# Edge keys as one row, loaded onto all partitions, in place of rows spread by matmuls

**Trace summary.** The page is one execution under the profiler, slowest core; times in us unless marked ns, Lnnn a source line. Parts: engine busy times, 40 slices in busy tenths (PEclk is TensorE's granted clock), DMA queues, the critical chain, the costliest instruction groups (busy, mean ns, idle before and its releaser), DMA issues. The chain is left out here.

```text
span 4285.5 us, 52165 instructions
## 1 busy us (share of the span) xinstructions
PE 3890.9 (91%) x18567; PEld 3195.5 (75%) x18567; DVE 2581.2 (60%) x3763; ACT 1414.9 (33%) x1444; POOL 1564.6 (37%) x614
## 2 busy tenths in 40 slices
PE   5999599999999999995999996997996998997899
PEld 3667588887888888883888884886885776776787
DVE  6998687887887887865444443554443333333544
ACT  1111466665665666652222221001112222222100
POOL 0466798997988888202333330000000000000000
PEclk8999899999999999996999998998998998999999
DMA  8665645236254647544232326884224666764322
GB/s 246 100 70 64 120 79 98 50 70 119 43 98 79 124 89 139 128 89 137 83 91 78 91 70 181 237 237 133 86 86 106 116 109 133 118 111 96 105 85 68
DMA packets 518830, 467.12 MB, mean 109 GB/s; under 512 B 371741, under 2 KB 422043, under 8 KB 516647
## 3 DMA queue, kind: packets, MB, share of 16 engines
q1 hardware_dynamic: 341846, 463.66, 44.9%
q0 software_dynamic: 176800, 1.07, 4.8%
HBM read 341.14 MB, written 122.53 MB: 108 GB/s over the span
## 5 line engine op out<-in xcount | busy, mean ns | idle before, releaser
L1343 POOL DMA_INDIRECT counts<-gat_add,gat_cell x425 | 1306.6, 3074 | 431.3 <-issue 273.4
L1416 PE MATMUL gat_acc<-gat_xp,gat_flipped 125*125 125x257 f32 x5000 | 1231.3, 383 | 3.1 <-ACT gat_flipped L1001 2.1
L1416 PEld LDWEIGHTS gat_acc<-gat_xp,gat_flipped 125*125 125x125 f32 x5000 | 884.9, 190 | 109.0 <-ACT gat_flipped L1001 3.6
L1001 ACT ACTIVATE gat_flipped<-gat_turned 125x375 f32<-125x375 f32 (+1 forms) x800 | 372.8, 494 | 515.3 <-PE gat_turned L1404 515.3
L1404 PEld LDWEIGHTS gat_turned<-ident,gat_wt 125*125 125x125 f32 x2500 | 401.1, 190 | 148.9 <-DVE gat_wt L1263 57.7
L1404 PE MATMUL gat_turned<-ident,gat_wt 125*125 125x125 f32 x2500 | 408.0, 275 | 96.0 <-DVE gat_wt L1263 96.0
L1256 DVE SCALAR_TENSOR_TENSOR gat_wt<-gat_wt 125x3125 f32<-125x3125 f32 x100 | 341.5, 3415 | 112.0 <-ACT gat_wt L989 111.9
L444 POOL TENSOR_TENSOR exp_x_rstd<-exp_x_var,exp_x_minus_half 125x1 f32<-125x1 f32 x25 | 13.6, 542 | 987.4 <-DVE exp_x_var L426 987.4
L1845 PE MATMUL prop_acc<-prop_hh,prop_c_hi 125*125 125x512 f32 x1250 | 311.0, 405 | 67.1 <-ACT prop_hh L1785 55.7
L1263 DVE TENSOR_TENSOR gat_wt<-gat_wt,gat_cnt 125x1625 f32<-125x1625 f32 x200 | 347.7, 1780 | 6.5 <-ACT gat_wt L995 6.5
L1241 DVE CUSTOM_DVE_ANT_0 gat_wt<-gat_srow,gat_gone 125x3125 f32<-125x3125 f32 x100 | 341.1, 3411 | 7.6 <-DMA gat_srow<-score_rows 1.3
(11 more groups left out here) (209 smaller groups left out, 5754.2 us busy)
## 6 DMA issues: line engine op xcount, KB each, us to landing
gat_cnt<-counts SPq DMA_DIRECT2D x50, 683.6 KB
prop_cnt<-counts SPq DMA_DIRECT2D x50, 683.6 KB
gat_xp<-xp SPq DMA_DIRECT2D x15, 1456.0 KB
gat_xp<-xp SPq DMA_DIRECT2D x15, 1344.0 KB
gat_srow<-score_rows SPq DMA_DIRECT2D x14, 1367.2 KB
val_cnt<-counts SPq DMA_DIRECT2D x25, 683.6 KB
counts<-gat_eye SPq DMA_DIRECT2D x5, 2735.2 KB
gat_x<-in_x SPq DMA_DIRECT2D x25, 448.0 KB
```

Of the source, the lines that this page charges most:

```text
L1001: nc.scalar.activation(flipped[:, c % BUFS, 0:CHUNKS[c], :], turned[0:P, c % BUFS, 0:CHUNKS[c], 0:P], ACT.Copy).then_inc(chunk_flipped, 1)
L1343: nc.gpsimd.indirect_dma_start(counts, bass.IndirectOffsetOnAxis(cell[:, q:q + 1], 0), add[:, q:q + 1], None, compute_op=ALU.add).then_inc ...
L1416: last = nc.tensor.matmul(acc[0:P, j, 0:C + 1], flipped[:, c % BUFS, b - START[c], :], xps[j][:, b, :], start=(b == 0), stop=(b == NB - 1))
```

**Starting point.**

| What | Value |
|---|---|
| timed runs, median (lowest to highest) | 4287.07 us (4282.19 to 4294.26) |
| profiled execution, its own time | 4287.29 us |
| its span in the trace | 4285.5 us |
| TensorE busy | 3890.9 us (91%) |
| VectorE busy | 2581.2 us (60%) |
| ScalarE busy | 1414.9 us (33%) |
| GpSimd busy | 1564.6 us (37%) |
| first and last compare start | 62.8 us, 398.7 us |
| start to start on VectorE, with the read of the accumulator | compare 0.40 us, score operation (two operands from SBUF, 256 elements) 0.35 us |
| a tile of the projection | about 15 us with compares, about 11 us in the last three, which have none |
| an eye store of four blocks | 2735.2 KB and 317.5 KB in two issues |
| spread matmuls | 107, median 487 ns |
| moved from and to HBM | 341.14 MB read, 122.53 MB written |

**Task.**

```python
def _L0_gnn_ref(x, edge_index, W, att_src, att_dst, bias):
    N, H, C = 3125, 4, 256
    xp = (x @ W).reshape(N, H, C)
    a_src = jnp.einsum('nhc,hc->nh', xp, att_src)
    a_dst = jnp.einsum('nhc,hc->nh', xp, att_dst)
    ...
    e = jax.nn.leaky_relu(a_src[src] + a_dst[dst], 0.2)
    m = jax.ops.segment_max(e, dst, num_segments=N)
    ee = jnp.exp(e - m[dst])
    z = jax.ops.segment_sum(ee, dst, num_segments=N)
    msgs = xp[src] * (ee / z[dst])[:, :, None]
    out = jax.ops.segment_sum(msgs, dst, num_segments=N)
    return jax.nn.relu(out.reshape(N, H * C) + bias)
...
x = x + _L0_gnn_ref(_layernorm(x), edge_index, ...)
```

**Patch.** The keys, which were already computed for other uses, are stored to DRAM as one row of 53125 numbers. Each tile of them is then loaded onto all 125 partitions by a DMA that reads the same row for every partition. VectorE compares straight from that tile in SBUF. The two converted copies of the edge ends, the pair, the spread matmuls and their two PSUM banks are gone. A buffer of keys is loaded again once the compares of its last tile are done, where it was once its spread matmuls were done.

```diff
-        ends_sb = sb("ends_sb", [2, 2, LINES, PART_E], F32R)
+        keys_sb = sb("keys_sb", [P, 2, LINES, PART_E], F32)
...
-                def store_ends(row, values):
-                    sp.dma_start(ends[row, 0:packed].rearrange("(c r p) -> r c p", c=FULL, p=P), values[:, 0:FULL, :].bitcast(F32)
-                                 ).then_inc(ends_stored, 16)
...
+                def store_keys():
+                    sp.dma_start(ends[0:packed].rearrange("(c r p) -> r c p", c=FULL, p=P), key_rm[:, 0:FULL, :]
+                                 ).then_inc(keys_stored, 16)
...
-                def load_ends(t):
-                    reach(sp, rows_made, (t - 1) * TILE_B)
+                def load_keys(t):
+                    reach(sp, compared, (t - 1) * TILE_W)
                     for s in range(LINES):
                         first = LINE_Q[s] * P + t * PART_E
                         n = min(PART_E, (LINE_Q[s] + LINE_G[s]) * P - first)
-                        sp.dma_start(ends_sb[:, t % 2, s, 0:n].bitcast(F32), ends[:, first:first + n]
-                                     ).then_inc(ends_in[t % 2], 16)
+                        rows_dma(sp, keys_sb[:, t % 2, s, 0:n], ends[first:first + n].partition_broadcast(P), keys_in[t % 2])
...
-                sp.wait_ge(ends_made, 4)
-                store_ends(0, dst_r)
-                store_ends(1, src_r)
+                sp.wait_ge(keys_made, 4)
+                store_keys()
...
-                sp.wait_ge(ends_stored, 64)
-                load_ends(0)
-                load_ends(1)
+                sp.wait_ge(keys_stored, 32)
+                load_keys(0)
+                load_keys(1)
...
                 def compare(n):
                     bank, s = n // LINES, n % LINES
-                    off = s * WE
-                    dve.wait_ge(rows_made, bank + 1)
+                    t, off = bank // TILE_B, (bank % TILE_B) * WE
+                    if n % TILE_W == 0:
+                        dve.wait_ge(keys_in[t % 2], LINES * ROWS_SEM * (t // 2 + 1))
...
-                            out=equal[:, q % 4, 0:size], in0=rows_ps[0:P, bank % 2, off:off + size], scalar=key[:, q:q + 1],
+                            out=equal[:, q % 4, 0:size], in0=keys_sb[:, t % 2, s, off:off + size], scalar=key[:, q:q + 1],
...
-                def spread(i):
-                    t, off = i // TILE_B, (i % TILE_B) * WE
-                    pe.wait_ge(ends_in[t % 2], LINES * 16 * (t // 2 + 1))
-                    reach(pe, compared, LINES * (i - 1))
-                    nc.tensor.matmul(rows_ps[0:P, i % 2, 0:LINES * WE].rearrange("p (s n) -> p s n", s=LINES), pair[:, :],
-                                     ends_sb[:, t % 2, :, off:off + WE], start=True, stop=True).then_inc(rows_made, 1)
...
-                                if number == 24 * (t == 0) + every * spread_now and spread_now < len(banks):
-                                    spread(banks[spread_now])
-                                    spread_now += 1
```

More of the change, by code:

```diff
@@ L628, in gat @@
         meet_i = sb("meet_i", [1, 1], F32)
-        pair = sb("pair", [2, P], F32R)
-        pair_f = sb("pair_f", [2, P], F32)
         key = sb("key", [P, COLS], F32)
@@ L639, in gat @@
         dst_i = sb2("dst_i", [128, 4, P], I32)
-        src_r = sb2("src_r", [128, 4, P], F32R)
-        dst_r = sb2("dst_r", [128, 4, P], F32R)
         setup.close()
@@ L660, in gat @@
         flat = project.enter_context(nc.psum_tensor("gat_flat", [128, KC, 128], F32))
-        rows_ps = project.enter_context(nc.psum_tensor("gat_rows_ps", [128, 2, 512], F32))
         acc_p = project.enter_context(nc.psum_tensor("gat_acc_p", [128, 2, D], F32))
@@ L687, in gat @@
         edges_in = own("edges_in")
-        ends_made = own("ends_made")
-        ends_stored = own("ends_stored")
-        ends_in = [own("ends_in0"), own("ends_in1")]
+        keys_stored = own("keys_stored")
+        keys_in = [own("keys_in0"), own("keys_in1")]
         far_set = own("far_set")
@@ L709, in gat @@
         weight_made = own("weight_made")
-        pair_set = own("pair_set")
-        pair_made = own("pair_made")
         slot_cast = own("slot_cast")
         shift_set = own("shift_set")
-        rows_made = own("rows_made")
         compared = own("compared")
@@ L797, in edges @@
                                  ).then_inc(edges_in, 16)
-                def store_ends(row, values):
-                    sp.dma_start(ends[row, 0:packed].rearrange("(c r p) -> r c p", c=FULL, p=P), values[:, 0:FULL, :].bitcast(F32)
-                                 ).then_inc(ends_stored, 16)
-                    sp.dma_start(ends[row, packed:EDGES].rearrange("(r p) -> r p", p=P), values[0:REST, FULL, :].bitcast(F32)
-                                 ).then_inc(ends_stored, 16)
+                def store_keys():
+                    sp.dma_start(ends[0:packed].rearrange("(c r p) -> r c p", c=FULL, p=P), key_rm[:, 0:FULL, :]
+                                 ).then_inc(keys_stored, 16)
+                    sp.dma_start(ends[packed:EDGES].rearrange("(r p) -> r p", p=P), key_rm[0:REST, FULL, :]
+                                 ).then_inc(keys_stored, 16)
                 def store_eye(part):
@@ L869, in _ @@
                     if t + 2 < TILES_E:
-                        load_ends(t + 2)
+                        load_keys(t + 2)
                 def load_counts(v):
@@ L876, in load_counts @@
                         sp.wait_ge(compared, WINDOWS)
-                        sp.wait_ge(rows_made, BANKS)
                         sp.wait_ge(cells_made, TILES_E)
@@ L1140, in _ @@
                 nc.vector.memset(key_rm[:, FULL, :], FAR).then_inc(far_set, 1)
-                nc.vector.memset(pair_f[:, :], 1.0).then_inc(pair_set, 1)
-                dve.wait_ge(pair_set, 1)
-                nc.vector.memset(pair_f[0:1, :], PITCH).then_inc(pair_set, 1)
                 nc.vector.memset(eye[:, :], 0).then_inc(eye_set, 1)
@@ L1149, in _ @@
                     nc.vector.memset(tile[:, (BANKS - 2) * LINES * WG:COLS], 0.0).then_inc(cleared, 1)
-                dve.wait_ge(pair_set, 2)
-                nc.vector.tensor_copy(pair[:, :], pair_f[:, :]).then_inc(pair_made, 1)
                 take_moments(0)
@@ L1155, in _ @@
                 for rows, cs in ((slice(0, 128), slice(0, FULL)), (slice(0, REST), slice(FULL, FULL + 1))):
-                    nc.vector.tensor_copy(dst_r[rows, cs, :], dst_i[rows, cs, :]).then_inc(ends_made, 1)
-                    nc.vector.tensor_copy(src_r[rows, cs, :], src_i[rows, cs, :]).then_inc(ends_made, 1)
                     nc.vector.scalar_tensor_tensor(out=key_rm[rows, cs, :], in0=dst_i[rows, cs, :], scalar=PITCH,
@@ L1355, in turn_flat @@
                     last.then_inc(flattened, 1)
-                def spread(i):
-                    t, off = i // TILE_B, (i % TILE_B) * WE
-                    pe.wait_ge(ends_in[t % 2], LINES * 16 * (t // 2 + 1))
-                    reach(pe, compared, LINES * (i - 1))
-                    nc.tensor.matmul(rows_ps[0:P, i % 2, 0:LINES * WE].rearrange("p (s n) -> p s n", s=LINES), pair[:, :],
-                                     ends_sb[:, t % 2, :, off:off + WE], start=True, stop=True).then_inc(rows_made, 1)
                 def project_tile(t):
                     b = t % 2
-                    banks = list(banks_of(t))
                     pe.wait_ge(x_hi_made, t + 1)
@@ L1369, in project_tile @@
                     reach(pe, evicted, 2 * (t - 1))
-                    number, spread_now, every = 0, 0, 5 if t == 0 else 10
                     for h in range(D // HALF):
@@ L1376, in project_tile @@
                             for m, (left, right) in enumerate(((x_hi, w_hi), (x_hi, w_lo), (x_lo, w_hi))):
-                                if number == 24 * (t == 0) + every * spread_now and spread_now < len(banks):
-                                    spread(banks[spread_now])
-                                    spread_now += 1
                                 last = nc.tensor.matmul(acc_p[0:P, b, span], left[:, b, c, :], right[:, c, span],
                                                         start=(c == 0 and m == 0), stop=(c == KC - 1 and m == 2))
-                                number += 1
                     last.then_inc(multiplied, 1)
@@ L1392, in _ @@
                 pe.wait_ge(key_copied, 6)
-                pe.wait_ge(pair_made, 1)
                 for t in range(NB):
@@ L1957, in scratch @@
             return nc.dram_tensor(name, shape, dt).ap()
-        ends = scratch("ends", (2, EDGES))
+        ends = scratch("ends", (EDGES,))
         lows = scratch("lows", (2, 4 * 128))
```

**Forecast.** VectorE was taken to set the projection's pace, busy 49.2 us of each 50. Terms -7.7 + 4.5 + 7 + 3 = +7 us, less 1 to 2 us for compares, led to 4293 us, 8 in 10 between 4275 and 4312.

**After the run.** Slower: a run takes 2.0% more time than it did.

| | before | after |
|---|---|---|
| timed runs, median (lowest to highest) | 4289.38 us (4282.19 to 4294.26) | 4374.93 us (4369.07 to 4389.95) |
| ratio | | 1.0205, 95% interval 1.0182 to 1.0228 |
| span of the profiled execution | 4285.5 us | 4370.3 us |

The page of the kernel after, cut: the span, the busy times by engine, and the DMA queues (packets, MB, share of 16 engines' span).

A forecast was written before the change was run, and what follows sets the result against it.

The forecast's parts named there:

- the scatters on GpSimd start later, but they have slack: GpSimd's scatters during the projection: a later start was expected to add nothing to the time.
- 1.25 MB in 15 us add only 82 GB/s: Key tile loads after the last eye store: the added DMA rate was expected to leave nothing waiting.
- the late tiles: Start of the projection: key tiles delayed by size and eye stores, +7 us in sum after 7.7 us of saved waits.
- the 4.5 us that I had put on it: First compare of the projection: expected to slip by the 4.5 us that loading a 1.25 MB key tile takes.
- 7 and 3 us on two tiles: Projection start: third key tile about 7 us late behind an eye store, the fourth some 3 us late.
- 7.7 us of waits for spread rows: Start of the projection: VectorE's waits for spread rows, apart from 9.4 us before the first compare, were to go.
- the compare: VectorE in the projection: reading SBUF instead of PSUM was expected to save at most 2 us over 425 compares.
- the other way out that I had named: Projection compares cost what the score operation does, 0.35 us instead of 0.40: 21 us back, about 4268 us; faster overall 0.17.
- TensorE: Projection: taking the spread matmuls off TensorE was expected to pay only where VectorE waits for them.

**Why the prediction was wrong.**

I forecast 4293 us (4275 to 4312), no clear change. Measured were 4374.93 us against 4289.38 us, ratio 1.0205.

**The main cause.** Each tile of keys now takes 1.25 MB of DMA, 22 times beside the projection, on the same DMA engines as GpSimd's scatters, the small indirect DMAs that add the merged edges to the matrix of counts. The engines' busy share rises from 0.65 to 1.07 between 200 and 250 us, in the projection, and by 450 us 64 scatters have run instead of 100. The attention stage may load the counts of a block only when the scatters for it have landed: between 440 and 900 us the queue of loads waits 159.6 us for them instead of 20.0 us. The mask that opens each step of the attention stage, made from a block's counts, waits 165.3 us for them in the whole stage instead of 87.9 us, and 69.6 us are lost between the start of the stage's first mask and of its last maximum. Two runs show it from both sides. With only the traffic added to the kernel before, and its matmuls and PSUM operands kept, it took 4353.71 us against 4283.21 us, 70.5 us more (ratio 1.0146), with 72 scatters by 450 us. With no traffic, and only the first scatter held back to 261 us, it took 4376.36 us against 4283.21 us (ratio 1.0206), with 59 scatters by 450 us.

**The step that failed: "the scatters on GpSimd start later, but they have slack".** That put the whole cost of the scatters at nothing, and the runs showed a loss of 69.6 us inside the attention stage in its place. I looked only at their start (127 us before, 137 us after) and not at their rate. Each waits for earlier ones to land. In 150 to 400 us those waits grew from 60.7 to 132.4 us and 80 scatters became 47, though GpSimd itself needs 2.05 us for one, and needed 2.02 us before. The trace before had already shown the lack of slack: the masks had waited 87.9 us for counts, in 8 waits, the queue of loads had waited 20.0 us for scatters between 440 and 900 us, and the last scatter started at 1741.0 us, near the end of the stage (its last maximum started at 1864.7 us). So any loss of rate had to come out there; after, the last scatter starts at 1839.3 us. "1.25 MB in 15 us add only 82 GB/s" was about right as a rate (79 became 145 GB/s between 200 and 250 us) and said nothing of what the waiting for a small transfer costs beside large ones. The Trainium skill (DMA: Bandwidth & Descriptors, section "Queues, rings and completion order") says that each DMA engine takes turns between the queues it has work for, and drains a whole packet of one before it switches; the trace agrees in that scatters on the one queue land later when the other queue's share goes from 47.1% to 93.6% in 150 to 400 us, but no run here shows the turns themselves. The Trainium skill (Perfetto Trace Analysis, section "DMA Instruction — SWDGE (GPSIMD)") says that the profiled end of such an instruction is the end of descriptor generation and not of the data's way; the trace agrees: about 2 us both times, with the delay only in the waits.

**A term mis-sized: the late tiles.** I had expected the first tiles of keys, queued behind the stores that clear the counts (the eye stores), to arrive late, and nothing to wait behind the last of these stores, +7 us in sum before the attention stage. It was +18.7 us. The first compare did not slip by the 4.5 us that I had put on it (60.9 us, before 62.8 us), but VectorE then waited for key tiles eleven more times, 26.8 us in all (40.3 less the 13.5 of the first), where I had put 7 and 3 us on two tiles, and gained back 7.7 us of waits for spread rows. The last compare started 22.7 us later (421.4 us, before 398.7 us). The direction and the place were right: 33.6 of the 40.3 us fall into the first 160 us; the other 6.7 us I had put at nothing.

**Right: the compare.** I expected at most 2 us from 425 compares, since an operation out of SBUF had shown the same time beside its elements. It took 475 ns out of SBUF against 473 ns out of PSUM. So the other way out that I had named, compares as short as the score operation and 21 us back, did not come either (21 us off 4287 us are 4266 us, not the 4268 us that I wrote). With the rows merely copied to SBUF first, and no traffic, the kernel kept its time (ratio 1.0013, 0.9998 to 1.0028). The Trainium skill (Perfetto Trace Analysis, section "Optimizing Scalar/DVE Operations") puts the data-access overhead of a VectorE operation at about 60 ns with SBUF and about 125 ns with PSUM; by that some 28 us would have come back (an estimate from that page, 425 x 65 ns), and the measurement decides against it here. The two other operands and the output lay in SBUF in both kernels.

**Right as far as seen: TensorE.** I had expected nothing from taking the spread matmuls (107 of them) off TensorE beyond VectorE's waits for their rows. TensorE is busy 40.61 us of 50 between 200 and 250 us, where it was 49.53, and between 55 and 440 us VectorE has no wait for it any more. Its mean granted clock fell, which I had not foreseen: 0.92 of full between 150 and 400 us, where it was 1.00, and 1.00 too with the traffic added and the spread matmuls kept (1.00 is 2.4 GHz, and the mean is over stretches at 2.4 and at 1.2 GHz). No run took the matmuls away alone.

**Open.** The added traffic alone gave 1.46%, the change 2.05%, and the intervals only just do not meet (1.0178 and 1.0182); by the medians it is 70.5 us against 85.6 us. The operand is not the whole of the rest (ratio 1.0013, at most 1.0028). In the profiles the stage opens 1.2 us earlier after the change than with the traffic alone (483.1 and 484.3 us), and the difference comes inside it, 12.9 us, beside 64 scatters by 450 us instead of 72. Why the scatters were slower still after the change is not shown. The lower clock and changed pace of TensorE without the spread matmuls may have a part in it, or the chip, since it is not known whether the two were timed on one: the kernel before itself differed by 27 us between two chips (4283.21 and 4310.5 us). No run tells these apart. Nor does one show where a scatter's landing loses its time, in the DMA engines or in the memory behind them.

**What to carry to other kernels.**

Before you replace a small transfer and a cheap matmul by a broadcast load, look for a chain of small dependent DMAs, such as scatters, that runs at the same time: what counts is how much later each of them lands, and not whether the bandwidth is enough. Look in the trace for the waits, however small and however far behind the stage, where that chain is already the last to arrive (here 87.9 us of masks waiting for counts, all in the next stage); they are where a lower rate comes out. To find a loss behind the changed stage, compare the start of the first and last instruction of each later stage before you explain anything in the stage itself.

**What the runs showed of the hardware that was not expected.**

- The rate of chained scatters, each of which waits for earlier ones to land, falls when the DMA engines are busy, at about 2 us of GpSimd each in every case. In 150 to 400 us 80 ran at a share of 0.62 (before), 58 at 0.97, 54 at 1.03 (with a load of pieces, or of one row for all partitions, added to the kernel before) and 47 at 1.02 (after). The share alone does not set the rate: on another chip 69 ran at 0.63 (compares out of SBUF, no added load) and 64 at 0.81 (half the added load).
- An operand of 250 float32 elements out of PSUM or SBUF makes next to no difference to this VectorE operation, 473 or 475 ns.
- The kernel before took 4283.21 us on one chip and 4310.5 us on another. Only ratios to the kernel before on the same chip could tell there what the SBUF operand (1.0013) and half the added load (1.0075) cost.
